# A graph attention layer on one core: the first two bands of rows computed as a square of chunks

### What does this kernel compute?

```python
h = jnp.maximum(layernorm(x), 0.0)                 # x: 8192 x 128 float32
Wh = h @ W                                         # 8192 x 128
s1, s2 = Wh @ a[:128, 0], Wh @ a[128:, 0]
e = leaky_relu(s1[:, None] + s2[None, :], 0.2)     # 8192 x 8192
masked = jnp.where(adj > 0, e, -9e15)              # adj: 8192 x 8192 int32, 268 MB
h_prime = softmax(masked, axis=1) @ Wh
out = x + elu(h_prime)
```

### What was edited?

Bands 0 and 1 run together. With a chunk of one band as the unit of work, the order is (band 0, chunk 0), (0, 1), (1, 0), (1, 1), (0, 2), (1, 2), (0, 3) and so on to (0, 7), (1, 7); both bands' sums are open in PSUM meanwhile. The preparation of chunks 2 to 7 of Wh is spread over the chunks of both bands, in three parts a chunk (3, 3 and 2 tiles) instead of two. The adjacency of the first units is issued ahead of the later rows of x. The first two chunks are weighed in halves of the band's rows, and the first unit is gated and turned in two parts: VectorE takes columns 0 to 127 of each run of 256, ScalarE the others. The row factors of band 0 have a buffer of their own and are formed in two halves. The row scale is a power of -0.5 on GpSimd, for chunk 1 too; VectorE normalises chunk 0. W a is formed by VectorE with a broadcast of a, and matmuls of a tiny constant (`warm`) stand at TensorE's start (20) and after the first row factors' transposes (6), in place of 16 ahead of those. The sums of band 0 are taken out at unit 2 of band 2, its elu follows at steps 2 to 4 of band 2.

```diff
+    SQUARE = 2
+    PARTS = (0, 3, 6, STEPS)
+    SUBS = len(PARTS) - 1
+    STREAM = SQUARE * CHUNKS
-    ROWS_BEHIND = {0: 3, 2: 4, 4: 5, 6: 6, 8: 7}
+    ROWS_BEHIND = {1: 2, 3: 3, 5: 4, 9: 5, 13: 6, 17: 7}
...
+        def place(n):
+
+            if n < 2 * SQUARE:
+                return n // SQUARE, n % SQUARE
+            return n % SQUARE, n // SQUARE
...
+            load_rows(0, (0, 1))
             sp.dma_start(wext[:, 0:F], w).then_inc(w_in, 16)
-            for group in (0, 1):
-                load_x(sp, 0, group)
-            for k in range(2):
-                sp.dma_start(a21[:, 1 - k:2 - k], a[k * F:(k + 1) * F, :]).then_inc(a_in, 16)
-            for k in range(1, EARLY + 1):
-                for group in (0, 1):
-                    load_x(sp, k, group)
+            load_rows(1, (0, 1))
             for u in range(RAW_SLOTS):
                 load_unit(sp, 0, u, (0, 1))
                 if u in ROWS_BEHIND:
-                    load_rows(ROWS_BEHIND[u], (0, 1))
+                    load_rows(ROWS_BEHIND[u], range(4))
 
...
+                        if isinstance(band, int) and band == SQUARE and u == 3:
+                            sp.wait_ge(r_stored, 16)
+                            load_factors(band, half)
+                        if isinstance(band, int) and band == SQUARE and u == UNITS // 2:
+                            store_done(0)
...
+                for s in range(RAW_SLOTS, SQUARE * UNITS):
+                    band, chunk = place(s // 2)
+                    sp.wait_ge(gate_ready, s - RAW_SLOTS + 1)
+                    load_unit(sp, band, 2 * chunk + s % 2, (0, 1), s)
+                    if s in ROWS_BEHIND:
+                        load_rows(ROWS_BEHIND[s], range(4))
+                band_of_loads(SQUARE, 0)
+                band_of_loads(SQUARE + 1, 1)
...
                 r = scale[:, part]
-                pool.wait_ge(seed_ready, n - EARLY + 1)
-                for k in range(3):
-                    of = seed[:, :].bitcast(F32) if k == 0 else r
-                    link(nc.gpsimd.tensor_tensor(root[:, :], of, of, ALU.mult))
-                    link(nc.gpsimd.tensor_tensor(root[:, :], root[:, :], late_var[:, :], ALU.mult))
-                    link(nc.gpsimd.tensor_scalar(root[:, :], root[:, :], -0.5, 1.5, ALU.mult, ALU.add))
-                    link(nc.gpsimd.tensor_tensor(r, of, root[:, :], ALU.mult))
+                link(nc.gpsimd.tensor_tensor(r, late_var[:, :], halves[:, :], ALU.pow))
...
-            for k in range(EARLY + 1):
-                for group in (2, 3):
-                    load_x(act, k, group)
-            load_unit(act, 0, 0, (2, 3))
-
...
+                def exp_first_rows(h):
+                    act.wait_ge(z_turned, h + 1)
+                    nc.scalar.activation(rfirst[:, h * UNIT:(h + 1) * UNIT], zps[0][:, h, :], ACT.Exp,
                                          scale=SLOPE - 1.0).then_inc(r_ready, 1)
 
+                def exp_second_rows():
+                    act.wait_ge(z_turned, 3)
+                    nc.scalar.activation(rbc[:, 1, :].rearrange("p (b i) -> p b i", b=2), zps[1], ACT.Exp,
+                                         scale=SLOPE - 1.0).then_inc(r_ready, 1)
+
...
+                def square_of_bands():
                     source_factors(0)
                     source_factors(1)
...
+                    exp_first_rows(0)
+                    exp_first_rows(1)
+                    second_words()
+                    load_stream(2)
+                    form_gates(0, 1)
+                    load_stream(3)
                     relu(2)
+                    source_factors(2)
                     relu(3)
...
+                    form_gates(0, 2)
+                    load_stream(4)
+                    source_factors(3)
+                    for s in range(3, SQUARE * UNITS):
+                        form_gates(0, s)
+                        load_stream(s + (AHEAD if s < UNITS else RAW_SLOTS))
+                        if s == UNITS - 1:
+                            load_stream(s + AHEAD + 1)
+                            load_stream(s + AHEAD + 2)
+                        if s == 4:
+                            exp_second_rows()
+                        prepare_chunks(s)
...
+                        if isinstance(band, int) and band == SQUARE and u == 2:
+                            take_sums(0, 0)
...
+            def normalise(odd):
+                for u in range(GROUP):
+                    t = odd * GROUP + u
+                    ins = nc.vector.tensor_scalar(xn[0][:, t, :], xs[:, t, :], scale[:, t:t + 1], shift[:, t:t + 1],
+                                                  ALU.mult, ALU.add)
+                ins.then_inc(xn_dve, 1)
+
...
+            dve.wait_ge(w_in, 16)
+            dve.wait_ge(a_in, 32)
+            product = a_product.rearrange("p (k f) -> p k f", k=2)
+            link(nc.vector.tensor_tensor(product, wext[:, 0:F].unsqueeze(1).to_broadcast([P, 2, F]),
+                                         a_spread.rearrange("p (k f) -> p k f", k=2), ALU.mult))
+            link(nc.vector.tensor_reduce(wext[:, F:FE], product, AX_X, ALU.add))
...
+                def turn_words(w):
+                    words = gate[:, 0, :, w * P:(w + 1) * P].bitcast(I32)
+                    return nc.vector.transpose(turned[:, 0, w, 0:UNIT], words)
+
+                def weigh_part(n, v, h):
+                    band, chunk = place(n)
+                    rows = slice(h * UNIT, (h + 1) * UNIT)
+                    jt = chunk * STEPS + v
+                    return nc.vector.scalar_tensor_tensor(
+                        weights[:, v % WT_SLOTS, rows], rfirst[:, rows], beta[:, jt:jt + 1],
+                        turned_bytes[:, n % 2, v // QUAD, rows, v % QUAD], ALU.max, ALU.mult)
+
...
                 def first_chunk():
                     dve.wait_ge(r_ready, 1)
-                    dve.wait_ge(turned_ready, 1)
+                    dve.wait_ge(first_turned, 1)
                     for v in range(STEPS):
-                        weigh_half(v)
+                        if v == QUAD:
+                            dve.wait_ge(turned_ready, 1)
+                        weigh_half(0, v)
                         if v == 1:
-                            statistics(3, 0)
-                        if v == 3:
-                            statistics(3, 1)
+                            take_products(1)
+                        if v == 2:
+                            dve.wait_ge(first_gates, 1)
+                            turn_words(1).then_inc(turned_ready, 1)
                     turn_ahead(1)
                     dve.wait_ge(turned_ready, 2)
+                    dve.wait_ge(r_ready, 2)
                     for v in range(STEPS):
-                        weigh_other_half(v)
-                        if v == 1:
-                            seeds(3)
-                        if v in (2, 3):
-                            take_products(v)
-                        if v == 3:
+                        weigh_other_half(0, v)
+                        if v == 2:
+                            take_products(2)
+                        if v in (4, 5):
+                            statistics(2, v - 4)
+                        if v == 6:
+                            turn_ahead(2)
+                            take_products(3)
                             z_of_tiles(TILES, TILES, 4)
-                        if v in (4, 6):
-                            statistics(4, v // 2 - 2)
-                        if v == 5:
-                            turn_ahead(2)
+
+                def second_chunk():
+                    dve.wait_ge(turned_ready, 3)
+                    for v in range(STEPS):
+                        weigh_half(1, v)
                     turn_ahead(3)
-
-                def first_band():
+                    dve.wait_ge(turned_ready, 4)
+                    for v in range(STEPS):
+                        weigh_other_half(1, v)
+                        if v in (1, 2):
+                            statistics(3, v - 1)
+                        if v in (3, 6):
+                            turn_ahead(3 + v // 3)
+
...
+            warm(2, 20)
...
                 def first_chunk():
-                    pe.wait_ge(wh_ready, 2)
-
-                    pe.wait_ge(ht_ready, 4)
                     for v in range(STEPS):
-                        if v == 2:
-                            products(2)
+                        if v % QUAD == 0:
+                            pe.wait_ge(wh_ready, 1 + v // QUAD)
+                        multiply_half(0, v, 0, half_ready, half_used)
+                    turn(2)
+                    products(2)
+                    for v in range(STEPS):
+                        if v == 1:
+                            turn(3)
                         if v == 4:
                             products(3)
-                        if v == 6:
-                            turn(4)
-                        multiply_half(v, 0, half_ready, half_used)
```

(146 more changed lines are left out.)

376 lines of the change are left out of this document (165 added, 211 removed).

### What did one profiled run look like?

The page is one execution under the profiler, slowest core; times in us unless marked ns, Lnnn a source line. Parts: engine busy times, 40 slices in busy tenths (PEclk is TensorE's granted clock), DMA queues, the critical chain, the costliest instruction groups (busy, mean ns, idle before and its releaser), DMA issues.

```text
span 979.1 us, 21343 instructions
## 1 busy us (share of the span) xinstructions
PE 952.1 (97%) x8448; PEld 947.5 (97%) x8448; DVE 844.5 (86%) x841; ACT 528.7 (54%) x358; POOL 60.8 (6%) x140
## 2 busy tenths in 40 slices
PE   4899999999999999999999999999999999999996
PEld 3899999999999999999999999999999999999995
DVE  4999889898888988898888988889888988889885
ACT  3778755655456545465446554564544654465520
POOL 3755200000000000000000000000000000000000
PEclk9999999999999999999999999999999999999998
DMA  9999999999999999999999999999999999999700
GB/s 250 315 344 339 327 248 288 335 275 355 331 301 266 307 336 305 278 280 337 325 289 284 273 352 297 301 267 310 330 313 276 267 335 326 290 287 283 224 1 24
DMA packets 276945, 280.73 MB, mean 287 GB/s; under 512 B 9696, under 2 KB 272032, under 8 KB 276896
## 3 DMA queue, kind: packets, MB, share of 16 engines
q1 hardware_dynamic: 140176, 143.48, 53.2%
q10 hardware_dynamic: 136720, 136.63, 50.1%
HBM read 275.84 MB, written 4.23 MB: 286 GB/s over the span
## 4 chain that ended last, share of the span: by engine, by line
PE 91%; DMA 3%; DVE 2%; POOL 1%; issue 1%; ACT 1%; SPq 1%; ACTq 0%; POOLq 0%
PE ps L1056 90%; DMA raw<-in_adj 3%; PE ps L1028 1%; PE ps L1065 0%; PE ps L1018 0%; DVE weights L756 0%; POOL big L305 0%; SPq L187 0%; POOL big L306 0%; DVE big L738 0%; DVE wh L695 0%; DVE big L881 0%; SPq L196 0%; POOL root L331 0%; ACT big L409 0%
## 5 line engine op out<-in xcount | busy, mean ns | idle before, releaser
L1056 PE MATMUL ps<-wh,weights 128*128 (+1 forms) x8064 | 905.0, 275 | 1.1 <-DVE weights L762 1.1
L1056 PEld LDWEIGHTS ps<-wh,weights 128*128 128x128 f32 x8064 | 903.1, 192 | 1.8 <-issue 1.2
L762 DVE SCALAR_TENSOR_TENSOR weights<-big,beta 128x1024 f32<-128x1024 f32 x504 | 636.2, 1274 | 107.2 <-PE ps L1056 105.5
L455 ACT ACTIVATE gate<-raw 128x4096 uint8<-128x4096 int32 x127 | 460.2, 3624 | 361.1 <-DVE big L738 317.0
L738 DVE STREAM_TRANSPOSE big<-gate 128x1024 int32<-128x1024 int32 x128 | 158.5, 1238 | 1.7 <-ACT gate L455 1.7
L482 ACT ACTIVATE big<-ps,rden 128x128 f32<-128x128 f32 x56 | 23.1, 412 | 15.2 <-issue 15.2
L483 ACT ACTIVATE big<-ps,rden 128x128 f32<-128x128 f32 x56 | 23.5, 419 | 0.0
L1079 PE MATMUL ps<-wh,weights 128*128 128x129 f32 x128 | 16.8, 287 | 2.9 <-ACT big L417 2.5
L578 ACT ACTIVATE big<-big 128x512 f32<-128x512 f32 x2 | 1.3, 630 | 33.7 <-DVE big L881 33.7
L1079 PEld LDWEIGHTS ps<-wh,weights 128*128 128x128 f32 x128 | 15.8, 201 | 3.5 <-issue 2.7
L1028 PE MATMUL ps<-wext,big 128*128 128x130 f32 x128 | 17.7, 295 | 0.4 <-issue 0.4
(11 more groups left out here) (98 smaller groups left out, 141.4 us busy)
## 6 DMA issues: line engine op xcount, KB each, us to landing
raw<-in_adj ACTq DMA_DIRECT2D x256, 512.0 KB, 11.1
raw<-in_adj SPq DMA_DIRECT2D x256, 512.0 KB, 11.4
out_x<-obuf SPq DMA_DIRECT2D x28, 128.0 KB, 10.6
big<-r_rows SPq DMA_DIRECT2D x6, 512.0 KB, 14.1
xs<-in_x ACTq DMA_DIRECT2D x16, 128.0 KB, 9.0
xs<-in_x SPq DMA_DIRECT2D x16, 128.0 KB, 10.5
out_x<-obuf SPq DMA_DIRECT2D x4, 64.0 KB, 1.7
out_x<-obuf ACTq DMA_DIRECT2D x4, 64.0 KB, 1.9
```

The costliest lines, as they stand in the source:

```text
L455: nc.scalar.activation(gate[:, u % GATE_SLOTS, :, :], raw[:, u % RAW_SLOTS, :, :], ACT.Sign)\
L762: nc.vector.scalar_tensor_tensor(weights[:, v % WT_SLOTS, :], rbc[:, half, :], beta[:, bass.ds(jt, 1)], turned_bytes[:, chunk, v // QUAD, ...
L1056: ins = nc.tensor.matmul(acc[half][:, t // BANK_TILES, t % BANK_TILES, 0:FD], weights[:, u % WT_SLOTS, t * P:(t + 1) * P], moving, start=s ...
```

### What were the times without the change?

| | |
|---|---|
| median of 3 runs | 979.11 us (978.39 to 979.31) |
| the profiled execution | 979.1 us |
| TensorE busy | 952.1 us (97%) |
| VectorE busy | 844.5 us (86%) |
| ScalarE busy | 528.7 us (54%) |
| GpSimd busy | 60.8 us (6%) |
| moved by DMA | 280.73 MB, mean 287 GB/s |

### Faster or slower?

Run time went up by 2.0%.

The changed kernel took 998.45 us (median of 4 runs, 996.32 to 1001.06) beside 978.96 us for the kernel before: a ratio of 1.0197, 95% interval 1.0185 to 1.0208. It is 19.5 us slower, where 3 us faster was forecast. The profiled executions differ by 17.6 us (996.7 against 979.1); these are spans of the core. The time on the device is 2.8 to 3.2 us longer than the span of the core in every run of the changed kernel and its variants, and 1.6 to 1.7 us in every run of the kernel before, so about 1.3 us of the loss lie outside the span, where no view of the profile shows them. The ratios in this document leave out the runs in which the chip was in its slower state, and the medians do not.

What follows compares the result with a forecast made beforehand. The prediction took TensorE to bound the kernel, busy all the time from about 50 us. Its terms, 4.5 - 1.0 - 0.9 - 1.0 + 1.5 - 0.5 = 2.6, rounded up to 3.0 us won, gave 976.1 us, range 973.3 to 979.6.

Steps and rivals of the forecast that it cites:

- The gain at the start: Start of the kernel: first weighted matmul near 22.5 us instead of 27.07, 4.5 us won.
- First adjacency at 18.5 us: Start: first adjacency unit lands at 18.5 us, not 21.11, with 0.5 MB less x ahead (1.5 to 2 us).
- the way from the landing to the matmul: Start, first unit's landing to first weighted matmul: 4.0 us instead of 6.0, by column halves and no wait for chunk 1's relus.
- The last 0.4 us of the forecast, for a fuller queue: End of the sum: 2.6 us rounded up to 3.0, since a fuller DMA queue at the start may give more.
- the allowance of 1 us for gaps and slow clock after the start: After the first matmul: VectorE, as full as TensorE with two chunks in halves, costs 1 us of small gaps and slower clock.
- the claim that the 1.45 us of idle time between 40 and 50 us would go: TensorE's idle time from 40 to 50 us should go, since x comes later: 1.5 us won in the sum.
- less x ahead means adjacency earlier: Start: two chunks of x (1.05 MB), not three or four, precede the first two units; 1.5 to 2 us won.
- its sentence on the other side: Strongest counter-case: ScalarE held issuing adjacency, band 0's sums 3 us late at band 2; start gains 2 us, 981 us; slower 0.12.
- ScalarE's first root: Start, in the counter-case: ScalarE issues four adjacency transfers before its first root and is held by the full queue.
- The tight spot at band 2: Band 2 needs band 0's sums, ended 14.3 us before; gate, DMA issue and 16 activations (6.7 us) just fit; 0.5 us allowed.

### Why was the prediction wrong?

The gain at the start was forecast well in size, and in part by luck. First adjacency at 18.5 us was forecast, and 16.75 measured; first weighted matmul 22.5, and 22.91 measured (27.07 before). So 4.2 us were won there, as the sum had it with 4.5. But of the way from the landing to the matmul, 6.0 us before, the forecast made 4.0, by the finer parts, and it took 6.2: nothing was won there, and an early landing made up for it. The last 0.4 us of the forecast, for a fuller queue, were in the landing already.

The step that failed was the allowance of 1 us for gaps and slow clock after the start, together with the claim that the 1.45 us of idle time between 40 and 50 us would go. TensorE idled 18 us between 22.9 and 148.3 us, in place of about 1.6 us before, and ran some 12 us each at a granted clock of 0.75 and 0.81 after the two long gaps, about 3.7 us of slow clock more than the kernel before has. The balance of the two profiled executions is 4.2 us won at the start, 16.3 us more of idle time after the first weighted matmul, and 5.5 us more of busy time there (slow clock, 1.2 us of transposes moved behind it, and a rest of some 0.6 us that is not assigned), which makes +17.6 us, 979.1 to 996.7. About 1.3 us more lie outside the core's span.

The main cause is ScalarE, where the issue of half of the adjacency, the gates and the short steps that TensorE needs stand in one stream in order. Three delays in it make 15.0 of the 18 us of idle time: 5.85 us because unit 2 of the adjacency came late, 3.05 us because a relu of 0.5 us stood behind a gate that waited for data, and 6.1 us because factors of 0.3 us stood behind six DMA issues in a row (three units caught up at once) that took 13.3 us. The prediction kept data and computing apart on ScalarE.

The data came late in this way. The prediction reasoned that less x ahead means adjacency earlier. That held for units 0 and 1. From unit 2 on the gates started later than before the change: unit 2 at 40.3 us against 37.2, unit 3 at 46.7 against 42.9, unit 8 at 83.4 against 79.3. ScalarE issued two units at once at its start, then nothing before 23.3 us; its queue ran dry, and the DMA moved 208 GB/s instead of 347. At the same time TensorE asked for more: in the old order about 92 of its matmuls from 27 to 91 us are transposes and products of the preparation, in the square 51 in the time from 22.9 to 91, so it comes sooner to where it needs the next unit. By 91 us it had done 433 weighted matmul records before the change, and 400 after, in spite of the earlier start.

Each of the three delays was taken away in a run, and its gap went with it. With ScalarE's halves of units 2 and 3 issued earlier, TensorE was busy 9.12 us between 40 and 50 us, against 4.15; but it waited 6.4 us for the relu of chunk 2 instead, the first weighted matmul came 1.6 us later, and the kernel took 996.87 us, the same as the changed kernel by the ratios (1.0185 and 1.0197). With the six issues moved to the end of the square the gap at 142 us was gone, and one of 6.6 us stood at the start of band 2, where ScalarE takes out the sums of band 0; the kernel took 1002.12 us. With early issues three units deep, and the relus and factors placed ahead of them, the gap at the relu of chunk 2 was gone, TensorE waited in many smaller places and 3.5 us at band 2, and the kernel took 992.72 us.

That the supply of adjacency matters to the square is shown from the other side. With ScalarE's issues made later, only by placing the relus and factors ahead of them, the kernel took 1012.20 us, a ratio to the kernel before of 1.0333 instead of 1.0197. With transfers slowed to 123 GB/s by filling half of their partitions the changed kernel took 1018.99 us (about 21 us more); the kernel before, slowed for 12 units instead of 28, took 989.84 (10.4 us more). Up to the gate of unit 15, where the same units are slowed in both, TensorE's idle time rose by 20.2 us in the changed kernel and by 5.1 in the kernel before.

The best variant, 991.95 us (1.0126), had the issues early and three units deep, and one unit to catch up at the end of the square. Its gates waited 5.2 us for adjacency, against 37.1 in the changed kernel, but that is not where the time came from: with two units deep and the same early issues the gates waited 47.8 us and TensorE idled just as long before 280 us (9.3 us, against 9.5). The two differ by the 8.6 us that TensorE waited at band 2 behind the larger catch-up.

The prediction had the danger of held issues in its sentence on the other side, but only for ScalarE's first root (its table load did wait until 9.7 us, and the first matmul was in time all the same) and for band 2, and with a price of 981. The tight spot at band 2 is real (0.5 us allowed): it cost nothing in the changed kernel, and 6.6 us as soon as ScalarE was held ahead of it.

The Trainium skill, page "DMA: Bandwidth & Descriptors", section "Issuing engines are not separate DMA queues", says that issuing from several engines at once saves only the sequencer's time for starting. In this case's trace more went with ScalarE's issues: 208 GB/s moved with SyncE's queue alone and 347 GB/s with both, in one and the same kernel. But SyncE's transfers fill partitions 0 to 63 and ScalarE's 64 to 127, and the half transfers show that the partitions matter by themselves (123 GB/s with both queues filled). So no run here shows that a second queue to the same partitions would carry more.

What stays open: the best variant was still 12.6 us slower than the kernel before. Against the kernel before it won 2.0 us at the first weighted matmul, idled 7.8 us more after it and was busy 4.1 us more (by the spans, 989.0 us against 979.1). It had waited 5.6 us for the relu, behind a gate that waited 4.7 us for data and behind held issues, and 2.3 us in the 40s, with slow clock after them. Putting the relus first took that gap away, and the time was the same (992.72 us). Whether the square would win with ample supply, as was predicted, or whether its chain of preparation costs something of its own, was not separated: the runs meant for it, with half transfers, turned out to slow the DMA. Another engine to issue ScalarE's half was not tried, and why the square kernels have 1.3 us more outside the core's span is open.

The row scale by a power on GpSimd shows no part in the loss: GpSimd is busy 48.9 us in place of 60.8, and none of TensorE's waits after the first weighted matmul names it.

### What carries over to other kernels?

When an order of work makes the bottleneck engine reach its data sooner, work out the landing time of every unit in the first stages, and not of the first alone: the program position of each issue on each queue, and the rate while one queue is empty. An engine that issues DMAs, prepares data and serves a short dependent step in one stream passes every hold on to the step behind it; look at what stands behind each burst of issues, and move such a burst only if nothing there is needed soon. Do not take the sum of an engine's waits for the loss of the engine that bounds the kernel: here it fell from 47.8 to 5.2 us, and TensorE's idle time in the square stayed. Work that seems an overhead on the bottleneck engine (here the preparation in the first band) may be what gives the data time to come.

### What did the runs show of the hardware?

- SyncE's and ScalarE's queues together moved 347 GB/s to partitions 0 to 127, SyncE's alone 208 to partitions 0 to 63, though the transfers' share of the 16 engines was about the same (110% with two, 113% with one).
- Transfers to 16 of each 32 partitions moved 123 GB/s in the changed kernel (155 in the kernel before; both with a few transfers of x among them), against some 345 to all, with adjacency packets of the same 1 KB.
- DMA issues in a row hold the engine that issues: six transfers of 0.5 MB took ScalarE 13.3 us, where two usually take 1.3. That the queue was full is inferred.
- After an idle gap of 5.9 us TensorE's granted clock was 0.75 in the mean of the next 12.3 us, and after one of 6.1 us 0.81 in 11.7 us.
